# A two-layer graph network: the setup joins the scatter program, two scatter tables for four, and the degree taken from the message stage

## The chip, the cores and the metric

One core of a Trainium2 chip runs the whole program. The metric is the device time of one execution in microseconds, given as the median of several runs. The engines are named as in the profile: PE multiplies matrices, DVE and ACT work elementwise, POOL does little elementwise work here and issues the indirect DMAs, SP issues most plain DMAs.

## The reference, cut to what matters

```python
# layer 0: x [3125, 256], 50000 edges sorted by dst, K [256, 256]
agg = segment_sum(edge_weight[:, None] * x[dst], src, 3125)
h = layernorm(x + relu(agg @ K + bias))
# layer 1
m = relu(concat[h[src], h[dst], edge_attr] @ eW1 + eb1) @ eW2 + eb2
agg = segment_sum(m, dst, 3125)
upd = relu(concat[h, agg] @ nW1 + nb1) @ nW2 + nb2
h1 = (h + upd, normalized by row) * gamma + beta
out = layernorm(h1 + h)    # layernorm: no gamma, beta
```

eW2 is applied after the segment sum, so eb2 must be added once per edge: the number of edges of each node, its degree, times eb2.

## The kernel before

The 50,000 edges are padded to 392 tiles of 128, the nodes to 3,200 in 25 blocks of 128 and 5 groups of 5 blocks. The edges are sorted by dst, so that the edges of a tile lie in a narrow window of nodes on that side; on the src side they lie anywhere.

**Setup (lines 271 to 511), a block of its own.** SP loads the index tables and x, transposed, in 25 pieces of 128 KB; PE computes x·K block by block (L394) with two slots of PSUM; ACT copies each block out (L364) and POOL stores it to `xk_scratch` (L378). ACT and SP fill four tables in DRAM, 3,328 KB each, one with the bias and three with zeros (L356, L341). POOL sets M to zero (L373). DVE makes the constants (L423 to L428), looks whether the edges are narrow enough for the fast program (`bad`, L463), and from dst makes a base node for each window (`mbase`). After that DVE and PE count the degree of each node by one-hots of dst in bf16 (L501, L503, L405), and SP stores it to `deg_scratch` (L345).

**Scatter stage (`neighbour_fast`, L560).** Of the 392 tiles 188 go by matrix: their weights are collected in M [128, 25·768] by PE (L732) and added by DVE (L648), turned by PE and copied by DVE (`turned`, L656), and multiplied with the first 768 rows of x·K (L769); ACT copies the sums into `aggd` (`block_sum`, L705). The other 204 tiles go by scatter. Per four tiles (k), SP loads the src row and four windows of 32 rows of `xk_scratch` (L598); DVE makes `hot`, `same`, the duplicates and the indices (L613 to L630); PE multiplies; ACT copies the 128x1024 messages (L701); and POOL issues one indirect DMA per tile that adds 128 rows of 256 into a table (L797). Scatter i goes to table i mod 4 and waits until scatter i−4 has landed. The messages and the indices have 12 slots, so that DVE's index computation for k waits until the four scatters of k−3 have landed.

**Node stage (about L1019 to L1175).** Per group of five blocks SP loads the four tables (`part`, L1144), DVE adds them and `aggd` (L1051, L1054) and normalizes; PE turns h (L1096) and multiplies it with the two halves of eW1 (L1106), which gives A and B in DRAM.

**Message stage (`message_sum`).** For each tile POOL gathers A by src (L1261). PE multiplies the picks and the edge attributes `lhs` with B's window and eW1 `rhs` (L1379); DVE adds the gathered rows (`join`, L1283); ACT does the relu (L1344); PE sums by dst (L1390) and turns; DVE adds into `sumT` (L1301), at a column that it reads into a register. The picks are made by ACT from the row of dst, one instruction per window of 64 nodes, four tiles long in the first 256 tiles, two in the others (132 windows). The order on each engine is the order in which the Python loops write it.

**Final stage.** Chunks of four blocks: PE applies eW2 (`ps_f`), DVE adds degree·eb2 (`aT`), PE and ACT run the update, and DVE and POOL normalize. Each chunk loads the degree, repeated over the partitions.

Of the kernel before, what the change touches and what calls it, by code (L numbers as in the profile page):

```python
# [26 lines left out]
F32 = mybir.dt.float32  # L27
BF16 = mybir.dt.bfloat16
# [11 lines left out]
TABLES = 4  # L40
# [9 lines left out]
def build(nc, a, out, n_nodes, n_tiles):  # L50
# [46 lines left out]
    P1 = 36  # L97
# [15 lines left out]
    deg_d = nc.dram_tensor("deg_scratch", (1, NP), F32, kind="Internal").ap()  # L113
# [5 lines left out]
    with ctx:  # L119
# [62 lines left out]
        half = sb(ctx, "half", [P, BPI])  # L182

# [11 lines left out]
        nw1 = sb(ctx, "nw1", [P, 4, HID])  # L195
        w2 = sb(ctx, "w2", [P, 4, D])
        eb2 = sb(ctx, "eb2", [P, 2])
        nw2 = sb(ctx, "nw2", [P, 4, D])
        nb1 = sb(ctx, "nb1", [P, 4])
        gam = sb(ctx, "gam", [P, D])  # L200
        bet = sb(ctx, "bet", [P, D])
        nb2 = sb(ctx, "nb2", [P, D])


# [12 lines left out]
        zero = sb(first_layer, "zero", [P, D])  # L217
# [17 lines left out]
        s_digit = sem("s_digit")  # L235
        s_cnt = sem("s_cnt")
        s_deg = sem("s_deg")
# [11 lines left out]
        s_xt = sems("s_xt", BPI)  # L249
# [29 lines left out]
        DB = 14  # L279

        st = ExitStack()
        with st:
            it_i = sb(st, "it_i", [P, KC], I32)
            ip_i = sb(st, "ip_i", [P, 1], I32)
            ones = sb(st, "ones", [P, P])
            dci = sb(st, "dci", [P, n_tiles], I32)
            chk = sb(st, "chk", [QT, 4, P], I32)
            real = sb(st, "real", [QT, 4, P])
            mn = sb(st, "mn", [QT, 4])
            mx = sb(st, "mx", [QT, 4])  # L290
            wfirst = sb(st, "wfirst", [QT, 4])
            sfirst = sb(st, "sfirst", [QT, 4])
            dfirst = sb(st, "dfirst", [QT, 4])
            wide = sb(st, "wide", [QT, 6])
            reach = sb(st, "reach", [QT, 3])
            odd = sb(st, "odd", [QT, 7, 4])
            bad = sb(st, "bad", [QT, 1])
            fast = sb(st, "fast", [P, 1])
            many = sb(st, "many", [P, 1])
            far = sb(st, "far", [P, 1])  # L300
            relD = sb(st, "relD", [P, ND])
            src_i = sb(st, "src_i", [P, ND], I32)
            src_h = sb(st, "src_h", [P, ND])
            lo = sb(st, "lo", [P, n_tiles], BF16)
            hi = sb(st, "hi", [P, n_tiles], BF16)
            iotab = sb(st, "iotab", [P, W], BF16)
            lohot = sb(st, "lohot", [P, 2, DB, W], BF16)
            hihot = sb(st, "hihot", [P, 2, DB, NK], BF16)
            degc = sb(st, "degc", [W, NK])
            degr = sb(st, "degr", [NK, W])  # L310
            kw = sb(st, "kw", [P, 2, D])
            xt = sb(st, "xt", [P, BPI, 2, P])
            xo = sb(st, "xo", [P, BPI, D])
            lo_i = sb(st, "lo_i", [P, n_tiles], I32)
            hi_i = sb(st, "hi_i", [P, n_tiles], I32)
            ps_x = pb(st, "ps_x", [P, 2, 512])
            ps_b = pb(st, "ps_b", [P, 512])
            ps_c = pb(st, "ps_c", [P, 512])
            ps_d = pb(st, "ps_d", [P, 512])
            ps_t = pb(st, "ps_t", [P, 512])  # L320

            with nc.Block() as block:  # L322
                @block.sync
                def _(sp):
                    xT = a["xT"].rearrange("(c p) n -> p c n", p=P)

                    def body(i, start, end):
                        for s in range(BPI):
                            if not start:
                                sp.wait_ge(s_xmm, i * BPI + (s + 1 - BPI))  # L330
                            sp.dma_start(xt[:, s, :, :], xT[:, :, bass.ds(i * NPI + s * P, P)]).then_inc(s_xt[s], 16)

                    sp.dma_start(kw[:, :, :], a["K"].rearrange("(c p) n -> p c n", p=P)).then_inc(s_kw, 16)
                    sp.dma_start(chk[:, :, :], a["dst_row"].rearrange("o (p g e) -> (o p) g e", g=4, e=P)).then_inc(s_chk, 16)
                    sp.dma_start(dci[:, :], a["dst_col"]).then_inc(s_dst, 16)
                    sp.dma_start(sci[:, :], a["src_col"]).then_inc(s_src, 16)
                    sp.dma_start(w_c[:, :], a["w_col"]).then_inc(s_w, 16)
                    over_blocks(sp, body)
                    sp.wait_ge(s_zero, 1)
                    for r in range(TABLES // 2, TABLES):  # L340
                        sp.dma_start(table[r].rearrange("(p n) c -> p n c", p=P),  # L341
                                     zero[:, None, :].broadcast_to([P, TR // P, D])).then_inc(s_tables[r], 16)
                    sp.wait_ge(s_w, 16)
                    sp.wait_ge(s_deg, 2)
                    sp.dma_start(deg_d.rearrange("o (k r) -> (o k) r", r=W), degr[:, :]).then_inc(s_chk, 16)  # L345
                    sp.wait_ge(s_chk, 32)
# [1339 lines left out]
```

## Time and profile before

| | us |
|---|---|
| median of 3 runs | 1431.23 (1424.85 to 1433.01) |
| profiled execution | 1437.34, its span 1435.6 |
| setup | 0 to 106 |
| first scatter to the end of the stage | 122.6 to 524 |
| node stage | 524 to 660 |
| message stage | 660 to 1245 |
| final stage | 1245 to 1436 |

| engine | busy us | share of the span |
|---|---|---|
| PE | 1173.3 | 82% |
| DVE | 827.9 | 58% |
| POOL | 813.2 | 57% |
| ACT | 610.8 | 43% |

The shares are means over five stages that have different limits; what a change in one stage is worth has to be read from the rows of that stage. Times in rows are counted from the start of the span. A row of a timeline gives the start, the duration, the engine, the line and, in brackets, the idle time of the engine ahead of it with what ended it.

### The profile page before, as it was taken

What the parts mean: (1) busy time and instruction counts of PE and PEld (TensorE: products, weight loads), DVE (VectorE), ACT (ScalarE), POOL (GpSimd) and SP (SyncE); (2) the same over time, 40 slices, a digit from 0 to 9 for tenths busy, and PEclk for the clock granted to TensorE, in tenths of its full rate; (3) what the DMA queues carried; (4) which work ended last, traced back from release to release, by engine and by line L of the source; (5) the groups of instructions that cost most, each with busy time, mean ns of one, the idle gap of its engine ahead of it and who ended that gap; (6) DMA issues with size and microseconds to landing.
All of it is one profiled execution on the core that took longest, in us unless ns stands there. A gap on an engine that the chain in (4) does not pass through costs nothing. (4 is left out here: it accounts for less than half of the span.)

```text
span 1435.6 us, 20865 instructions
## 1 busy us (share of the span) xinstructions
PE 1173.3 (82%) x4757; PEld 534.2 (37%) x4757; DVE 827.9 (58%) x2329; ACT 610.8 (43%) x1354; POOL 813.2 (57%) x695
## 2 busy tenths in 40 slices
PE   5546767868798928895999999979988888699996
PEld 3443433323366613342222222222233333255554
DVE  7687767868854526544555555635555555323345
ACT  1104554544422202233666666646766776311000
POOL 6104888877887722335777777746766664023222
PEclk9756787877999968997999999989999999899998
DMA  9806888787887758887999999979899999212210
GB/s 323 274 1 125 127 127 124 117 149 118 125 126 112 102 118 273 288 279 221 304 286 273 271 272 267 284 231 268 251 272 261 267 259 239 67 58 68 72 39 31
DMA packets 171855, 268.00 MB, mean 187 GB/s; under 512 B 22844, under 2 KB 107325, under 8 KB 171724
## 3 DMA queue, kind: packets, MB, share of 16 engines
q0 software_dynamic: 62832, 136.02, 43.1%
q1 hardware_dynamic: 102060, 123.62, 30.1%
q10 hardware_dynamic: 6832, 6.95, 1.4%
q8 instruction: 42, 0.69, 0.2%
q14 instruction: 89, 0.73, 0.2%
HBM read 199.97 MB, written 66.52 MB: 186 GB/s over the span
## 5 line engine op out<-in xcount | busy, mean ns | idle before, releaser
L1261 POOL DMA_INDIRECT gat_ma<-A_scratch,sci x392 | 374.5, 955 | 178.8 <-issue 97.5
L1379 PE MATMUL ps_p_ma<-rhs_ma,lhs_ma 128*128 128x512 f32 x784 | 407.2, 629 | 55.7 <-DMA lhs_ma<-in_eaT 34.8
L797 POOL DMA_INDIRECT table_scratch<-msg_q,idx_q x204 | 318.2, 1560 | 145.8 <-ACT msg_q L701 85.0
L1344 ACT ACTIVATE gat_ma<-gat_ma 128x512 f32<-128x512 f32 x392 | 240.7, 622 | 165.3 <-DVE gat_ma L1283 165.2
L1283 DVE TENSOR_TENSOR gat_ma<-ps_p_ma,gat_ma 128x512 f32<-128x512 f32 x392 | 259.0, 680 | 10.2 <-PE ps_p_ma L1379 9.8
L1379 PEld LDWEIGHTS ps_p_ma<-rhs_ma,lhs_ma 128*128 128x128 f32 x784 | 124.2, 191 | 294.2 <-DVE gat_ma L1283 137.7
L732 PE MATMUL ps_k_d<-kr_d,lw_d 128*128 128x250 f32 (+3 forms) x376 | 160.9, 551 | 69.9 <-DVE M L648 35.5
L1301 DVE TENSOR_TENSOR sumT<-ps_t_ma,sumT 128x128 f32 x264 | 75.0, 284 | 134.9 <-PE ps_t_ma L1398 132.2
L732 PEld LDWEIGHTS ps_k_d<-kr_d,lw_d 128*128 128x128 f32 x376 | 76.8, 236 | 136.7 <-issue 90.9
L1390 PE MATMUL ps_a_ma<-gat_ma,hot_ma 128*32 128x512 f32 x784 | 104.6, 606 | 1.9 <-ACT gat_ma L1344 1.9
L680 ACT ACTIVATE sq_d<-iotaK,nlo 128x128 f32<-128x128 f32 x188 | 74.0, 394 | 57.8 <-PEq L322 57.8
L1330 ACT ACTIVATE sq_ma<-drow_ma,nwin 64x512 f32<-64x512 int32 (+1 forms) x132 | 79.7, 604 | 38.8 <-DMA drow_ma<-in_dst_row 38.6
L1277 DVE TENSOR_TENSOR hot_ma<-iota,relS 128x128 f32<-128x128 f32 x98 | 27.8, 285 | 107.1 <-PE ps_a_ma L1390 107.0
L1526 ACT ACTIVATE uT<-ps_z,nb 128x512 f32<-128x512 f32 (+1 forms) x28 | 18.0, 641 | 163.7 <-PE ps_z L1497 163.7
L769 PE MATMUL ps_g_d<-xkd,mt_d 128*128 128x256 f32 x300 | 77.9, 399 | 11.5 <-ACT aggd L705 7.4
L701 ACT COPY msg_q<-ps_m_q 128x1024 f32<-128x1024 f32 x51 | 51.7, 1013 | 83.5 <-PE ps_m_q L751 81.4
L637 DVE TENSOR_SCALAR kr_d<-iotaK,key,w_c 128x250 f32<-128x250 f32 (+3 forms) x188 | 82.5, 458 | 0.0
L1614 POOL TENSOR_TENSOR rstd<-vare,half 128x4 f32<-128x4 f32 (+1 forms) x14 | 14.5, 1034 | 115.2 <-DVE vare L1560 115.2
L1039 POOL TENSOR_TENSOR bo<-bo,eb 128x512 f32<-128x512 f32 x25 | 34.3, 1373 | 75.0 <-ACT bo L1134 75.0
L615 DVE TENSOR_SCALAR same_q<-srow_q,src_c,w_c 128x128 f32<-128x128 int32 x204 | 76.6, 376 | 0.0
L687 ACT ACTIVATE lw_d<-sq_d 128x128 f32<-128x128 f32 x188 | 56.2, 299 | 43.6 <-PE ps_k_d L732 43.5
L617 DVE SCALAR_TENSOR_TENSOR junk_q<-srow_q,src_c,tri 128x128 f32<-128x128 int32 x204 | 70.6, 346 | 0.0
(150 smaller groups left out, 1475.8 us busy)
## 6 DMA issues: line engine op xcount, KB each, us to landing
rhs_ma<-B_scratch SPq DMA_DIRECT2D x132, 128.0 KB, 6.4
srow_q<-in_src_row SPq DMA_DIRECT2D x51, 256.0 KB, 3.9
part<-table_scratch SPq DMA_DIRECT2D x20, 640.0 KB, 6.2
drow_ma<-in_dst_row SPq DMA_DIRECT2D x98, 128.0 KB
lhs_ma<-in_eaT SPq DMA_DIRECT2D x98, 128.0 KB, 6.5
table_scratch<-zero SPq DMA_DIRECT2D x2, 3328.0 KB, 19.8
win_q<-xk_scratch SPq DMA_DIRECT2D x204, 32.0 KB
A_scratch<-ao SPq DMA_DIRECT2D x25, 256.0 KB, 3.6
```

Of the source, the lines that this page charges most:

```text
L615: dve.tensor_scalar(same[:, r, j, :], srow[:, r, j, :], src_c[:, t:t + 1], w_c[:, t:t + 1], ALU.is_equal, ALU.mult).then_inc(q_hot, 1)
L637: dve.tensor_scalar(kr[:, t % 4, 0:n], iotaK[:, 0:n], key[:, t:t + 1], w_c[:, t:t + 1], ALU.is_equal, ALU.mult).then_inc(d_kr, 1)
L732: pe.matmul(ps_k[:, g % 2, 0:n], lw[:, t % 4, :], kr[:, t % 4, 0:n], start=t == dense_tiles[g][0], stop=t == dense_tiles[g][-1]).then_inc( ...
L769: pe.matmul(ps_g[:, 0:D], mt[:, u % 3, z * P:(z + 1) * P], xkd[:, c, :], start=c == 0, stop=c == KT - 1).then_inc(d_gm, 1)
L797: pool.indirect_dma_start(table[i % TABLES][:, :], bass.IndirectOffsetOnAxis(ap=idx[:, s:s + 1], axis=0), msg[:, s, :], None, compute_op=A ...
L1261: pool.indirect_dma_start(gat[:, t % NGAT, :], None, A_d[:, :], bass.IndirectOffsetOnAxis(ap=sci[:, t:t + 1], axis=0)).then_inc(m_gat[t % ...
L1283: dve.tensor_tensor(gat[:, t % NGAT, :], ps_p[:, t % 4, :], gat[:, t % NGAT, :], ALU.add).then_inc(m_join, 1)
L1301: dve.tensor_tensor(cols, ps_t[:, o % 2, :].rearrange("p (q n) -> p q n", n=P)[:, :, j * SW:(j + 1) * SW], cols, ALU.add).then_inc(m_add, 1)
L1330: act.activation(sq[:, b % 2, 0:n * P].rearrange("p (j e) -> p j e", e=P), drow[:, q:q + n, :], ACT.Square, bias=nwin[0:W, t:t + 1]).then_ ...
L1344: act.activation(gat[:, t % NGAT, :], gat[:, t % NGAT, :], ACT.Relu).then_inc(m_relu, 1)
L1379: pe.matmul(ps_p[:, t % 4, :], lhs[:, t % (4 * NQ), :], rhs[:, b % 4, :], start=True, stop=True).then_inc(m_prod, 1)
L1390: pe.matmul(ps_a[j * SW:(j + 1) * SW, o % 2, :], hot[:, t % (4 * NQ), :], gat[:, t % NGAT, :], start=r == 0, stop=r == len(sum_tiles[4 * o ...
```

## The change

- The setup is part of `neighbour_fast`: no block border between. PE first does the two small products of the check (`bad`, `dst_c`), then x·K with four slots of PSUM. x comes in five pieces of 640 KB with two slots, and the product is stored in five pieces of 640 KB by POOL, from `aggd`, where ACT copies it. SP loads the first src rows before it waits for these stores.
- TABLES is 2. Both tables start at zero and are filled by ACT's queue from a zeroed part of M, in pieces of 13 KB. The bias is added in `block_sum`. The node stage loads two tables per group.
- M is set to zero by DVE (13 of 25 blocks) and ACT (12).
- The one-hot count of the degree is gone. ACT's picks in the message stage also sum along their rows (`accum_out`); per batch of 32 windows (the last two of 24 and 12) DVE halves and transposes the counts (`fix`), SP stores them (`cnt_store`, 8 KB) and loads them repeated over all partitions (`cnt_load`, 1 MB), and DVE adds each window's 64 values into `deg` at a column read into a register (`degree`): 120 windows two per step, 12 after all else.
- The dense tiles are spread over steps 8 to 131 of the scatter stage, instead of 0 to 143. `same` is one instruction for four tiles, without the weight, which a new instruction puts into `hot`. `turned` goes from DVE to ACT, `block_sum` from ACT to DVE.
- The final stage has no loads of the degree.

```diff
-TABLES = 4
+TABLES = 2
-    P1 = 36
+    P1 = 33
+    DSTART = 8
+    FILL = 2
+        FW = TR // P // FILL * D
+                        for r in range(TABLES):
+                            act.dma_start(table[r].rearrange("(p a n) c -> p a (n c)", p=P, a=FILL),
+                                          zeros[:, None, :].broadcast_to([P, FILL, FW])).then_inc(s_tables[r], 16)
-                    pool.memset(M[:, :, :], 0.0).then_inc(s_m, 1)
+                        dve.memset(M[:, 0:ZF, :], 0.0).then_inc(s_zero, 1)
+                        dve.memset(M[:, ZF:ZV, :], 0.0)
+                            if b % 2 and ZV + b // 2 < NB:
+                                act.copy(M[:, ZV + b // 2, :], M[:, 0, :]).then_inc(s_m, 1)
+                        rows(0)
+                        rows(1)
+                        sp.wait_ge(m_tab0, 3)
+                        for g in range(NI):
+                            sp.wait_ge(s_xst[g], 16)
-            dense_at.setdefault(t * SUB1 // ND, []).append(t)
+            dense_at.setdefault(DSTART + t * (SUB1 - DSTART) // ND, []).append(t)
+        batches = [(0, 32), (32, 64), (64, 96), (96, 120), (120, NBW)]
+            first = win_tiles[b1 - 1][0]
+            fix_at.setdefault(first - 3, []).append(m)
+            cst_at.setdefault(min((first + 16) // 4, QT), []).append(m)
+            cld_at.setdefault(min((first + 16) // 4 + 1, QT), []).append(m)
+            for b in range(b0, b1):
+                deg_at.setdefault(min(first + 12 + (b - b0) // 2, n_tiles), []).append(b)
+                        dve.memset(cnt[:, :], 0.0).then_inc(m_cnt, 1)
+                            dve.memset(deg[:, :], 0.0)
                             dve.memset(sumT[:, :, :], 0.0).then_inc(m_tab, 1)
+                            at = dve.value_load(mbase_i[0:1, win_tiles[b][0]:win_tiles[b][0] + 1], min_val=0, max_val=NP - W)
+                            if i == 0:
+                                dve.wait_ge(m_cld[m % 2], 16 * (m // 2) + 16)
+                            if b:
+                                dve.wait_ge(m_deg, b)
+                            cols = deg[:, bass.ds(at, W)]
+                            dve.tensor_tensor(cols, cntb[:, m % 2, i, :], cols, ALU.add).then_inc(m_deg, 1)
-                                           ACT.Relu, bias=1.0, scale=-1.0).then_inc(m_pick, n)
+                                           ACT.Relu, bias=1.0, scale=-1.0,
+                                           accum_out=cnt[:, slot[b]:slot[b] + 1]).then_inc(m_pick, n)
```

The order on PE at the start, before (`ps_x` is the product, `s_xcp` counts ACT's copies of it):

```order
L394 MATMUL ps_x<-kw,xt 128x256 [waits s_xt0,s_kw]
L394 MATMUL ps_x<-kw,xt 128x256
L394 MATMUL ps_x<-kw,xt 128x256 [waits s_xt1]
L394 MATMUL ps_x<-kw,xt 128x256
L394 MATMUL ps_x<-kw,xt 128x256 [waits s_xcp,s_xt2]
```

and after (L656 and L658 are the check, which stood behind all of the product):

```order
L656 MATMUL ps_p_q<-bad,ones 128x1 [waits s_bad]
L658 MATMUL ps_g_d<-dst_c,ones 128x392 [waits s_bad]
L651 MATMUL ps_m_q<-kw,xt 128x256 [waits s_xt0,s_kw]
L651 MATMUL ps_m_q<-kw,xt 128x256 x7
L651 MATMUL ps_m_q<-kw,xt 128x256 [waits s_xcp]
```

The check now waits for DVE (`s_bad`) ahead of the product.

The order on POOL at the first scatters, before (`q_add0` to `q_add11` are raised when a scatter has landed):

```order
L797 DMA table0_scratch<-msg_q,idx_q 3328x256 [waits s_tables0,q_idx,q_msgc]
L797 DMA table1_scratch<-msg_q,idx_q 3328x256 [waits s_tables1]
L797 DMA table2_scratch<-msg_q,idx_q 3328x256 [waits s_tables2]
L797 DMA table3_scratch<-msg_q,idx_q 3328x256 [waits s_tables3]
L797 DMA table0_scratch<-msg_q,idx_q 3328x256 [waits q_add0,q_idx,q_msgc]
L797 DMA table1_scratch<-msg_q,idx_q 3328x256 [waits q_add1]
```

and after:

```order
L744 DMA table0_scratch<-msg_q,idx_q 3328x256 [waits s_tables0,q_idx,q_msgc]
L744 DMA table1_scratch<-msg_q,idx_q 3328x256 [waits s_tables1]
L744 DMA table0_scratch<-msg_q,idx_q 3328x256 [waits q_add0]
L744 DMA table1_scratch<-msg_q,idx_q 3328x256 [waits q_add1]
L744 DMA table0_scratch<-msg_q,idx_q 3328x256 [waits q_add2,q_idx,q_msgc]
L744 DMA table1_scratch<-msg_q,idx_q 3328x256 [waits q_add3]
```

The third scatter now waits for the first, where the fifth did.

The order on DVE in the message stage at tile 136, before (`gat_ma` are the joins, `hot_ma` the one-hots by dst, `pack_i` the columns of `sumT`):

```order
L1283 TENSOR_TENSOR gat_ma<-ps_p_ma,gat_ma 128x512 [waits m_gat16,m_prod]
L1277 TENSOR_TENSOR hot_ma<-iota,relS 128x128 [waits m_sum]
L1283 TENSOR_TENSOR gat_ma<-ps_p_ma,gat_ma 128x512 [waits m_gat17,m_prod]
L1283 TENSOR_TENSOR gat_ma<-ps_p_ma,gat_ma 128x512 [waits m_gat18,m_prod]
L1289 TENSOR_LOAD pack_i
```

and after:

```order
L1280 TENSOR_TENSOR gat_ma<-ps_p_ma,gat_ma 128x512 [waits m_gat16,m_prod]
L1274 TENSOR_TENSOR hot_ma<-iota,relS 128x128 [waits m_sum]
L1314 TENSOR_LOAD mbase_i
L1314 ISA x2
L1320 ISA [waits m_cld0]
L1320 TENSOR_TENSOR deg<-cntb_ma,deg 128x64
L1314 TENSOR_LOAD mbase_i
L1314 ISA x2
L1320 ISA [waits m_deg]
L1320 TENSOR_TENSOR deg<-cntb_ma,deg 128x64
L1280 TENSOR_TENSOR gat_ma<-ps_p_ma,gat_ma 128x512 [waits m_gat17,m_prod]
```

Between two joins there are now two register loads and two additions, and the first of a batch waits for the load of the counts (`m_cld0`).

## Rows read from the trace of the kernel before

**Rows 1.** Windows: the stage, busy us (instructions) of each engine, clock, DMA share, GB/s.
```profile
106.65:524.10 417.45, 313.64 (x1642) 175.98 (x1642) 278.36 (x1115) 167.38 (x503) 318.25 (x204) 0.84 0.78 118
...
660.00:1245.00 585.00, 525.91 (x1832) 168.23 (x1832) 328.44 (x755) 378.02 (x722) 374.54 (x392) 0.97 0.93 255
```

**Rows 2.** Timeline of POOL: memset of M, then scatters.
```profile
1.69 16.09 POOL L373 MEMSET M<- 128x19200 f32 x1
...
122.59 1.69 POOL L797 DMA_INDIRECT table_scratch<-msg_q,idx_q  x1 [72.79 <-ACT msg_q L701]
...
135.75 1.54 POOL L797 DMA_INDIRECT table_scratch<-msg_q,idx_q  x1 [0.30 <-issue]
...
202.71 1.63 POOL L797 DMA_INDIRECT table_scratch<-msg_q,idx_q  x1 [0.31 <-issue]
...
292.28 1.74 POOL L797 DMA_INDIRECT table_scratch<-msg_q,idx_q  x1 [0.30 <-DMA table_scratch<-msg_q,idx_q]
...
301.20 1.54 POOL L797 DMA_INDIRECT table_scratch<-msg_q,idx_q  x1 [1.58 <-DMA table_scratch<-msg_q,idx_q]
...
512.31 1.54 POOL L797 DMA_INDIRECT table_scratch<-msg_q,idx_q  x1 [0.30 <-issue]
```

**Rows 3.** Timeline of DVE in the setup.
```profile
1.74 16.34 DVE L425 CAST iotaK<-it_i 128x400 f32<-128x400 int32 x1
...
47.00 0.16 DVE L480 TENSOR_SCALAR fast<-ps_c 128x1 f32<-128x1 f32 x1 [19.98 <-PE ps_c L399]
...
104.67 0.22 DVE L508 COPY degr<-ps_t 50x64 f32<-50x64 f32 x1 [0.39 <-PE ps_t L409]
```

**Rows 4.** Timeline of SP's DMA issues: the first window loads.
```profile
108.66 3.64 SPq L598 DMA_DIRECT2D win_q<-xk_scratch  x4
```

**Rows 5.** The page's rate of the DMA queues in 40 slices of 35.9 us.
```profile
GB/s 323 274 1 125 127 127 124 117 149 118 125 126 112 102 118 273 288 279 221 304 286 273 271 272 267 284 231 268 251 272 261 267 259 239 67 58 68 72 39 31
```

**Rows 6.** DVE's index computation L630: its engine's idle time by what ended it, us, times.
```profile
  DMA table_scratch<-msg_q,idx_q: 39.0, 19
```

**Rows 7.** Timeline of DVE: three of these 19, first and last among them.
```profile
139.93 0.16 DVE L630 TENSOR_TENSOR idx_q<-jump_q,src_c 128x4 int32<-128x4 f32 x1 [0.57 <-DMA table_scratch<-msg_q,idx_q]
...
206.57 0.16 DVE L630 TENSOR_TENSOR idx_q<-jump_q,src_c 128x4 int32<-128x4 f32 x1 [1.13 <-DMA table_scratch<-msg_q,idx_q]
...
301.06 0.16 DVE L630 TENSOR_TENSOR idx_q<-jump_q,src_c 128x4 int32<-128x4 f32 x1 [3.80 <-DMA table_scratch<-msg_q,idx_q]
```

**Rows 8.** Timeline of PE at two group borders of the node stage.
```profile
576.69 0.44 PE L1096 MATMUL ps_th<-ident,h 128*128 128x128 f32 x2 [2.64 <-DVE h L1082]
576.97 3.36 PE L1106 MATMUL ps_ab<-wa,hT 128*128 128x512 f32 x4
...
594.25 1.88 PE L1106 MATMUL ps_ab<-wa,hT 128*128 128x512 f32 x4
...
600.53 0.44 PE L1096 MATMUL ps_th<-ident,h 128*128 128x128 f32 x2 [2.68 <-DVE h L1082]
```

**Rows 9.** Timeline of DVE: additions of table parts at the node stage's start.
```profile
532.91 1.49 DVE L1051 TENSOR_TENSOR acc<-part,acc 128x1280 f32<-128x1280 f32 x1 [0.46 <-DMA part<-table_scratch]
534.79 1.49 DVE L1051 TENSOR_TENSOR acc<-part,acc 128x1280 f32<-128x1280 f32 x1 [0.39 <-DMA part<-table_scratch]
```

**Rows 10.** Timeline of DVE: the memset of `sumT`, and additions into it at the end.
```profile
662.76 10.72 DVE L1267 MEMSET sumT<- 128x12800 f32 x1 [21.72 <-issue]
...
1241.72 0.29 DVE L1301 TENSOR_TENSOR sumT<-ps_t_ma,sumT 128x128 f32 x1 [0.27 <-DVE sumT L1301]
1242.62 0.29 DVE L1301 TENSOR_TENSOR sumT<-ps_t_ma,sumT 128x128 f32 x1 [0.61 <-DVE sumT L1301]
```

**Rows 11.** Windows of the message stage: three periods of eight tiles, two of four.
```profile
806.14:838.69 32.55, 31.57 (x109) 9.45 (x109) 18.48 (x43) 22.03 (x39) 22.90 (x24) 1.00 0.99 270
1106.39:1117.67 11.28, 10.69 (x41) 3.80 (x40) 6.95 (x19) 8.26 (x18) 7.62 (x8) 1.00 0.94 272
```

**Rows 12.** Timeline of PE while the weights of the final stage are loaded.
```profile
950.20 5.49 PE L1379 MATMUL ps_p_ma<-rhs_ma,lhs_ma 128*128 128x512 f32 x6 [8.21 <-DMA lhs_ma<-in_eaT]
```

More of the change, by code:

```diff
@@ L547, in build, with window_tables, step @@
         q_add = sems("q_add", 12)
+        def window_tables(dve, s_tab, more):
+            seq = [0]
+            def step(ins):
+                seq[0] += 1
+                ins.then_inc(s_tab, 1)
+                dve.wait_ge(s_tab, seq[0])
+            step(dve.tensor_scalar(base[:, :], base[:, :], float(W), None, ALU.add))
+            step(dve.tensor_copy(base_i[:, :], base[:, :]))
+            more(step)
+            return seq[0]
         NQD = (n_tiles - ND) // 4
@@ L592, in _ @@
                                          .broadcast_to([P, 4, P])).then_inc(q_srow[k % 2], 16)
+                        rows(0)
[3 more added lines that the diff above has]
+                            sp.wait_ge(s_xst[g], 16)
+                        for k in range(NQD):
+                            t = ND + 4 * k
+                            if k >= 2:
+                                rows(k)
                             for j in range(4):
@@ L606, in _, with step @@
                     def _(dve):
+                        done = [0]
+                        def step(ins):
+                            done[0] += 1
+                            ins.then_inc(s_const, 1)
+                            dve.wait_ge(s_const, done[0])
+                        dve.memset(M[:, 0:ZF, :], 0.0).then_inc(s_zero, 1)
+                        dve.memset(ones[:, :], 1.0)
+                        dve.memset(wide[:, 0:1], 10.0)
+                        dve.wait_ge(s_iota, 2)
+                        dve.tensor_copy(iota[:, :], it_i[:, 0:W])
@@ new lines, in _ @@
+                        step(dve.tensor_scalar(first_b[:, :], first_b[:, :], float(NP - W), None, ALU.min))
+                        message_tables(dve, m_tab0, True)
+                        dve.tensor_scalar(relP[:, :], relS[:, ND:n_tiles], far[:, :], None, ALU.add)
+                        step(dve.tensor_tensor(relD[:, DP:ND], dst_c[:, DP:ND], mbase[:, DP:ND], ALU.subtract))
+                        for a0, a1, wd in widths:
+                            rel = relS if a1 <= DP else relD
+                            ins = dve.scalar_tensor_tensor(key[:, a0:a1], src_h[:, a0:a1], float(wd), rel[:, a0:a1], ALU.mult, ALU.add)
@@ L776, in _ @@
                                 dense(t)
-                            if k < NQD and j == 0:
+                            if 0 <= k < NQD and j == 0:
                                 picks(k)
@@ L1254, in _ @@
                                 sp.dma_start(nb2[:, :], a["nb2"].broadcast_to([P, D])).then_inc(f_gb, 16)
+                        for m in cst_at.get(QT, []):
+                            cnt_store(m)
+                        for m in cld_at.get(QT, []):
+                            cnt_load(m)
                     @block.gpsimd
@@ L1313, in _ @@
                                 add(k)
+                            for m in fix_at.get(s, []):
+                                fix(m)
+                            for b in deg_at.get(s, []):
+                                degree(b)
                         for s in sorted(add_at):
@@ L1319, in _ @@
                                     add(k)
+                        for b in deg_at.get(n_tiles, []):
+                            degree(b)
                     @block.scalar
```

513 lines of the change are left out of this document (236 added, 277 removed).

## The prediction

> **What bounds the kernel now.** I first cut the span into its stages. The scatter stage holds 417 of 1436 us and the message stage 585 [rows 1]. In the first, PE is busy 75% and DVE 67%, and POOL 318 us, all of it in 204 indirect DMAs: POOL sets the pace. The first of these starts at 122.59 and the last at 512.31 [rows 2], so one comes every 389.7 / 203 = 1.92 us. Their own work is 1.54 us, with 0.30 from the end of one to the start of the next: 1.845 when nothing else waits. In the message stage PE bounds: busy 526 of 585 us, at a granted clock of 0.97, which is close to the upper of the two levels.
>
> Ahead of that lies the setup. POOL's memset of M takes 16.09 us [rows 2], and a DVE cast beside it shows 16.34 us for 400 elements [rows 3]: DVE gets nothing done until POOL is finished. Later DVE idles 19.98 us until PE, busy with x·K, comes to its check. Then the degree count ends at 104.67 [rows 3], and only behind the block border do the window loads start, at 108.66 [rows 4]. The first scatter comes 13.9 us after those.
>
> **Setup: first scatter from 122.6 to about 58.** The degree count and the border go; what is late next is the stored x·K table, which every window load reads. The DMA queues moved 323 GB/s in the first 35.9 us and 274 in the second [rows 5]. By then the new program has to move two tables (6.6 MB), x (3.3), the stored product (3.3) and about 1 MB of small things: 14.2 MB. At some 300 GB/s that is 47 us if the fills must finish first, and about 30 us for the rest plus half the fills if they yield. From 44, between those, and 13.9 more, the first scatter starts at 58: **−64.6 us**. Bounds: 50 (−73) and 70 (−53); the latter since only two pieces of x are in flight at once and the fills use larger packets. M's zeroing costs DVE 5·768 elements at the memset rate of 10.72 us for 12,800 [rows 10], 3.2 us, hidden behind the loads of x; without that cover it would cost 3.2 us. The check by PE now comes first, so that the DVE idle of 19.98 us goes, but it was not the end of the path and I count nothing for it.
>
> **Scatters: two tables for four.** Scatter i now waits for scatter i−2 to have landed, not i−4. So the pace becomes half of (landing time + restart) wherever that exceeds 1.845 us. The trace of before doesn't show this wait, since with four tables POOL rarely meets it. But it shows landings: 19 times the index computation of DVE stood still until an earlier scatter had landed [rows 6]. The first: landed by 139.93 [rows 7], issued at 135.75 [rows 2], 4.18 us. The last: 301.06 against 292.28, 8.78 us. The smallest: 206.57 against 202.71, 3.86 us. Mean of the 19: 4.95 us. These rows are the waits, and so the late landings; nearest to the mean of all is something between the smallest and their mean, and I take 4.4 us. With a restart of 0.14 us (POOL's row of 301.20 against 301.06) the pace is 4.54 / 2 = 2.27 us, 203 × 2.27 = 460.8 us: **+71 us**. Bounds: 3.86 us gives (4.00 / 2 − 1.92) × 203 = +16; 4.95 gives +127, an end that counts the late ones alone, so for the range I stop at +100.
>
> These rows show 3.9 to 8.8 us from issue to landing. The Trainium skill, page "DMA: Bandwidth & Descriptors", section "Anatomy of one DMA — SWDGE (gpsimd) path", fits 2.0 us plus bytes over 436 GB/s for such a DMA; an estimate by that page of the Trainium skill for 128 KB is 2.3 us, by which the second scatter back would have landed and the term would be nothing. The trace disagrees with that figure, and the measurement decides.
>
> DVE and PE feed POOL. Dense tiles now come at 1.52 instead of 1.31 a step, while the copy of M's turned blocks goes to ACT and four `same` products become one instruction. DVE's 278 us over 204 steps is 1.36 us a step [rows 1]; 0.2 to 0.4 more stays under 2.27. So neither takes over from POOL: nothing.
>
> **Node stage.** Two fewer table loads and adds per group. At the start adds follow each other by 1.9 us [rows 9], so two fewer give −3.8. At each of four group borders PE waits 2.64 to 2.68 us for DVE's h; then the granted clock has fallen, and four matmuls take 3.36 us where they take 1.88 a little later [rows 8]. If DVE is 3 to 4 us earlier, the wait and most of the dear start go: up to 4.1 us a border, and I take 3.6. −3.8 − 4 × 3.6 = **−18 us** (bounds −4, should the remaining loads land no earlier, and −23).
>
> **Message stage.** Four costs, none in the kernel before.
> - Memset: sumT's takes 10.72 us for 12,800 elements and stands ahead of the first join [rows 10]. deg adds 3,200 and cnt little: +2.9 us.
> - Bursts. 120 of 132 windows get their degree by a register load and a 64-element add each, two per step, in four bursts of 16, 16, 16 and 12 steps. What follows a register load is dearer: the add at 1241.72 came 0.55 us after the one ahead, the one at 1242.62, with a load between, 0.90 us [rows 10]. The new add is half as wide, so I take 0.8 (ends 0.55, if the load hides behind the semaphore, and 0.9). A DVE step in the first half is 10.85 / 8 = 1.36 us, of which 18.48 / 32.55 is busy [rows 11]: 0.59 us free. In the second half 0.54 is free. Two additions take 1.6, so each step overruns by 1.0: 16.2 + 17 + 17 + 12.7 = 63 us. Of each burst PE can cover about four steps, 5.4 us, with its four product buffers; behind DVE's join are queued ACT's relu and PE's sums, and past that PE stands. 63 − 22 = +41 us (bounds 11, with 0.55 us each, and 75, with 0.9 and no cover).
> - Last batch: 12 additions behind everything else, 12 × 0.8 = +9.6 (6.6 to 10.8).
> - Five 1 MB loads. The DMA share is 0.99 in steady state [rows 11], so 1 MB at 270 GB/s is 3.7 us. When some 2.5 MB of weights passed on the same queue, PE waited 8.21 us for its lhs [rows 12]: 3.3 us per MB. Also the second to fourth load is issued only a few steps before DVE needs it. Four inside the loop: +10 (0, if the buffers cover them, to 20).
>
> Sum: 2.9 + 41 + 9.6 + 10 = **+63.5 us** (24 to 107). The adds of rows 10 show 0.35 us for a load between. The Trainium skill, same page, section "Latency and other measured facts", puts the floor of such a load at some 600 ns; an estimate by it would make an addition 1.1 us and the bursts about 75 us. The trace shows less, so its value stands.
>
> The final stage no longer loads the degree; DVE waits there for it, but PE runs on: nothing.
>
> **How the numbers follow.** −64.6 + 71 − 18 + 63.5 = +52. The profiled execution took 1437.3 us (span 1435.6), 6.1 above the median: 1437.3 + 52 − 6.1 = **1483 us**. Chance 0.58; its own range 1450 to 1525.
>
> **Rivals.** (1) The other side: a scatter lands, with half the traffic in flight, at or below the smallest row. From 3.55 us down, the wait for i−2 falls inside the two paces of 1.845 and costs nothing: 1483 − 71 = 1412, faster. At 3.86 us it is 1428. For it: two scatters in flight rather than up to four contend less. Against it: all 19 rows are above 3.55. The estimate by the Trainium skill's page "DMA: Bandwidth & Descriptors" would put it here. Chance 0.17, of which 0.11 faster and 0.06 within 0.5%. (2) The degree loads hide (0.55 us each, DMA covered): message term 20.5, 1440 us, for which DVE's idle of 43% speaks, and against it that its free 0.59 us a step is less than one addition. Chance 0.13, mostly still slower. (3) Both: about 1370 to 1385, 0.04. (4) The change doesn't do in the setup what it says: the fills, in packets several times as large as those of x, go first, and the first scatter comes at 80: 1505, 0.08.
>
> The range 1425 to 1530 leaves out (3), the lower part of (1) and a little above. Faster by over 0.5%: 0.11 + 0.04 = 0.15. Within 0.5%, about what a measurement of this kernel can tell from no change: 0.06 + 0.03 = 0.09. Slower: 0.76.
>
> **What would show it.** First scatter near 58; scatters in pairs, with POOL's idle named after the landing of a scatter and not issue; a stage from first to last of about 460 us. Node borders without PE's 2.6 us wait. In the message stage four stretches, at tiles 136, 264, 330 and 378, where PE's idle is released by DVE's gat and DVE is full. The prediction is wrong if scatters keep to 1.9 us, if PE's busy share stays at 97% in these stretches, or if the first scatter comes after 75.

## The result

The changed kernel takes 1527.9 us in the median of 4 runs, against 1432.1 us of the kernel before in the same comparison: 1.066 times as long, 95% interval 1.061 to 1.072. 1483 us were forecast, within 1425 to 1530. The direction and the two main costs were right, the loss was mis-sized: 96 us in place of 52. The time lies 2 us inside the whole range and 3 us above the range that the main case gave itself, 1450 to 1525.

The profiled execution took 1521.5 us (span 1519.6), 84 us more than that of before. The starts of a few instructions divide those 84 us:

| step | before | after | change | forecast |
|---|---|---|---|---|
| start to first scatter | 122.6 | 60.4 | −62.2 | −64.6 |
| first to last scatter | 389.7 | 477.9 | +88.2 | +71 |
| last scatter to the node stage's first instruction on POOL | 11.8 | 11.6 | −0.2 | 0 |
| from there to the message stage's first on DVE | 138.7 | 119.1 | −19.5 | −18 |
| from there to the first join | 11.2 | 17.4 | +6.2 | +2.9 |
| first join to the last sumT addition | 569.2 | 630.9 | +61.7 | +51 |
| additions of deg behind it, to the end of the last | 0 | 9.7 | +9.7 | +9.6 |
| rest | 192.4 | 192.6 | +0.2 | 0 |

**The scatters.** Timeline of POOL after: the first scatters, a stretch in mid-stage and the last. They answer [rows 2].

```profile
60.37 1.74 POOL L744 DMA_INDIRECT table_scratch<-msg_q,idx_q  x1 [11.73 <-ACT msg_q L618]
62.42 1.56 POOL L744 DMA_INDIRECT table_scratch<-msg_q,idx_q  x1 [0.30 <-issue]
67.73 1.55 POOL L744 DMA_INDIRECT table_scratch<-msg_q,idx_q  x1 [3.75 <-DMA table_scratch<-msg_q,idx_q]
...
365.08 1.54 POOL L744 DMA_INDIRECT table_scratch<-msg_q,idx_q  x1 [1.42 <-DMA table_scratch<-msg_q,idx_q]
366.93 1.54 POOL L744 DMA_INDIRECT table_scratch<-msg_q,idx_q  x1 [0.31 <-issue]
369.05 1.54 POOL L744 DMA_INDIRECT table_scratch<-msg_q,idx_q  x1 [0.58 <-DMA table_scratch<-msg_q,idx_q]
371.11 1.54 POOL L744 DMA_INDIRECT table_scratch<-msg_q,idx_q  x1 [0.52 <-DMA table_scratch<-msg_q,idx_q]
373.42 1.54 POOL L744 DMA_INDIRECT table_scratch<-msg_q,idx_q  x1 [0.77 <-DMA table_scratch<-msg_q,idx_q]
...
538.31 1.54 POOL L744 DMA_INDIRECT table_scratch<-msg_q,idx_q  x1 [0.30 <-issue]
```

The idle time in the brackets is named after the landing of a scatter, in pairs at first (365.08 waits, 366.93 doesn't), and one after the other once a late landing has broken the pair (369.05 to 373.42). POOL's waits after, as what waited, for what, us in total, times and the longest:

```profile
POOL table_scratch L744 <- DMA table_scratch<-msg_q,idx_q: 137.4, 139, 4.1
POOL table_scratch L744 <- issue: 20.4, 61, 0.7
POOL table_scratch L744 <- ACT msg_q L618: 14.5, 4, 11.7
```

139 of the 203 later scatters waited for a landing; strict pairs would have been 101.

**The setup.** Timeline of DVE, answering [rows 3], and of SP's issues, answering [rows 4]:

```profile
5.01 0.36 DVE L436 CAST iotaK<-it_i 128x400 f32<-128x400 int32 x1
...
13.03 0.15 DVE L485 TENSOR_SCALAR fast<-ps_p_q 128x1 f32<-128x1 f32 x1
```

```profile
52.69 7.98 SPq L412 DMA_DIRECT2D win_q<-xk_scratch  x8
```

The cast beside which POOL no longer clears M takes 0.36 us instead of 16.34, the check is through at 13 instead of 47, and the window loads, which wait for the stored product, start at 52.7 instead of 108.7. The next rows show what PE waited for ahead of the first scatter: in the kernel before, and then in the changed one, there with POOL's last store of the product.

```profile
114.39 0.66 PE L740 MATMUL ps_p_q<-same_q,hot_q 128*32 128x128 f32 x8 [9.76 <-DVE same_q L615]
```

```profile
47.77 0.87 POOL L733 DMA_DIRECT2D xk_scratch<-aggd  x1 [4.04 <-ACT aggd L590]
...
57.77 1.23 PE L691 MATMUL ps_m_q<-win_q,pick_q 32*128 32x256 f32 x8 [10.50 <-DMA win_q<-xk_scratch]
```

Before, PE waited for DVE's work on the edges; after, that work is done when the windows arrive, and the scatter follows the window loads by 7.7 us instead of 13.9.

**The node stage.** Timeline of PE at two group borders, answering [rows 8]:

```profile
589.04 1.98 PE L1053 MATMUL ps_ab<-wa,hT 128*128 128x512 f32 x4 [0.59 <-ACT hT L1072]
...
608.17 1.98 PE L1053 MATMUL ps_ab<-wa,hT 128*128 128x512 f32 x4 [0.60 <-ACT hT L1072]
```

A group takes 19.1 us, where two borders of before lay 23.8 us apart. The wait for DVE's h and the four matmuls of 3.36 us behind it are gone.

**The message stage.** Timeline of DVE: the memsets ahead of the first join, answering [rows 10], a part of the first burst, the second burst's first addition, and two additions at the end:

```profile
669.82 2.73 DVE L1263 MEMSET deg<- 128x3200 f32 x1 [0.61 <-issue]
675.16 10.72 DVE L1264 MEMSET sumT<- 128x12800 f32 x1 [2.62 <-issue]
...
871.04 0.29 DVE L1274 TENSOR_TENSOR hot_ma<-iota,relS 128x128 f32<-128x128 f32 x1 [3.22 <-PE ps_a_ma L1416]
871.81 0.23 DVE L1320 TENSOR_TENSOR deg<-cntb_ma,deg 128x64 f32 x1 [0.48 <-issue]
872.57 0.23 DVE L1320 TENSOR_TENSOR deg<-cntb_ma,deg 128x64 f32 x1 [0.53 <-DVE deg L1320]
872.71 0.69 DVE L1280 TENSOR_TENSOR gat_ma<-ps_p_ma,gat_ma 128x512 f32<-128x512 f32 x1
...
1076.32 0.23 DVE L1320 TENSOR_TENSOR deg<-cntb_ma,deg 128x64 f32 x1 [10.25 <-DMA cntb_ma<-cnt_scratch]
...
1326.05 0.22 DVE L1320 TENSOR_TENSOR deg<-cntb_ma,deg 128x64 f32 x1 [0.53 <-DVE deg L1320]
1326.80 0.23 DVE L1320 TENSOR_TENSOR deg<-cntb_ma,deg 128x64 f32 x1 [0.52 <-DVE deg L1320]
```

An addition takes 0.75 us from start to start, 0.23 of it work. At 1076.32 DVE stood 10.25 us for the counts. PE's timeline in the two places shows who waits for that:

```profile
873.45 1.12 PE L1405 MATMUL ps_p_ma<-rhs_ma,lhs_ma 128*128 128x512 f32 x2 [1.49 <-DVE gat_ma L1280]
...
877.85 1.13 PE L1405 MATMUL ps_p_ma<-rhs_ma,lhs_ma 128*128 128x512 f32 x2 [1.65 <-DVE gat_ma L1280]
...
1077.96 2.08 PE L1405 MATMUL ps_p_ma<-rhs_ma,lhs_ma 128*128 128x512 f32 x2 [9.86 <-DVE gat_ma L1280]
```

The window of the first burst, in the columns of [rows 11]:

```profile
871.04:914.30 43.26, 32.30 (x90) 9.17 (x89) 25.77 (x74) 21.55 (x42) 21.09 (x22) 0.92 0.68 196
```

PE is busy 75% of it, where it was 97% in [rows 11], and the granted clock is 0.92, where it was 1.00.

All four bursts, before and then after: the sums over the 32 tiles from 136, 264 and 330 and over the last 13, from join to join.

```profile
sum 163.89, PE 145.42 PEld 49.15 DVE 91.73 ACT 109.65 POOL 93.54; mean PE 36.36 PEld 12.29 DVE 22.93 ACT 27.41 POOL 23.39
```

```profile
sum 230.12, PE 165.03 PEld 51.45 DVE 120.60 ACT 115.88 POOL 93.20; mean PE 41.26 PEld 12.86 DVE 30.15 ACT 28.97 POOL 23.30
```

The stretches take 66 us more. PE's own work on the same matmuls grew by 19.6 of them: the granted clock was 1.00 in all four before and 0.94, 0.88, 0.90 and 0.85 after.

### The profile page after: what moved, and what is told of

The parts are those of the page before. It is cut to its first block and busy times, and to the rows that moved or that the text cites. A ratio compares the mean times of both kernels' runs of the same rounds, so it can differ in the third digit from the quotient of the medians.

```text
span 1519.6 us, 20471 instructions
## 1 busy us (share of the span) xinstructions
PE 1184.9 (78%) x4364; PEld 528.5 (35%) x4364; DVE 767.4 (50%) x2288; ACT 648.4 (43%) x1511; POOL 788.4 (52%) x673
## 5 line engine op out<-in xcount | busy, mean ns | idle before, releaser
L1405 PE MATMUL ps_p_ma<-rhs_ma,lhs_ma 128*128 128x512 f32 x784 | 420.9, 644 | 97.4 <-DVE gat_ma L1280 73.0
L670 PE MATMUL ps_k_d<-kr_d,lw_d 128*128 128x250 f32 (+3 forms) x376 | 170.4, 589 | 84.6 <-DVE M L553 38.6
L670 PEld LDWEIGHTS ps_k_d<-kr_d,lw_d 128*128 128x128 f32 x376 | 85.1, 255 | 153.0 <-issue 112.8
L711 PE MATMUL ps_g_d<-xkd,mt_d 128*128 128x256 f32 x300 | 85.2, 425 | 43.1 <-DVE aggd L562 36.7
L531 DVE TENSOR_TENSOR idx_q<-jump_q,src_c 128x4 int32<-128x4 f32 x51 | 8.4, 164 | 147.9 <-DMA table_scratch<-msg_q,idx_q 147.7
L711 PEld LDWEIGHTS ps_g_d<-xkd,mt_d 128*128 128x128 f32 x300 | 57.6, 205 | 66.5 <-DVE aggd L562 34.1
L625 ACT COPY mt_d<-ps_k_d 128x512 f32<-128x512 f32 (+1 forms) x38 | 22.1, 582 | 115.5 <-PE ps_k_d L701 115.5
```

The source lines that it names most:

```text
L670: pe.matmul(ps_k[:, g % 2, 0:n], lw[:, t % 4, :], kr[:, t % 4, 0:n], start=t == dense_tiles[g][0], stop=t == dense_tiles[g][-1]).then_inc( ...
L711: pe.matmul(ps_g[:, 0:D], mt[:, u % 3, z * P:(z + 1) * P], xkd[:, c, :], start=c == 0, stop=c == KT - 1).then_inc(d_gm, 1)
L1405: pe.matmul(ps_p[:, t % 4, :], lhs[:, t % (4 * NQ), :], rhs[:, b % 4, :], start=True, stop=True).then_inc(m_prod, 1)
```

## The experiments

Ten kernels, of which e1 to e9 ran once, each read by its own stages, since the same two-table scatter stage took 478 to 490 us in the seven runs of it that start from the changed kernel. "Scatters" is the first to the last scatter, "message" the first join to the last sumT addition, both in us.

| kernel | time | first scatter | scatters | message | behind it |
|---|---|---|---|---|---|
| before | 1432.1 | 122.6 | 389.7 | 569.2 | 192.4 |
| changed | 1527.9 | 60.4 | 477.9 | 630.9 | 202.3 |
| e1 four tables | 1479.0 | 70.8 | 400.5 | 637.3 | 202.4 |
| e2 three tables | 1464.9 | 66.5 | 408.5 | 634.6 | 202.0 |
| e3 no degree | 1451.1 | 58.5 | 481.3 | 569.4 | 192.5 |
| e4 spread | 1512.9 | 56.9 | 482.2 | 623.6 | 201.8 |
| e5 loads only | 1459.4 | 59.1 | 484.4 | 573.0 | 192.7 |
| e6 no register | 1492.6 | 59.9 | 484.9 | 601.5 | 196.7 |
| e7 placed | 1488.1 | 60.5 | 490.2 | 577.1 | 211.3 |
| e8 fill in 1 KB | 1525.3 | 56.9 | 487.1 | 629.9 | 202.5 |
| e9 before, two tables | 1505.5 | 115.9 | 484.0 | 567.3 | 191.4 |
| e10 mended | 1406.9 | 64.4 | 403.1 | 590.1 | 203.5 |

### Four tables, three tables, and two in the kernel before

```diff
-TABLES = 2
+TABLES = 4          # e1; 3 in e2
+                        for r in range(2, TABLES):    # ACT, behind its copies of the product
+                            fill(r)
```

> The changed kernel with four tables for two; the two extra fills are issued by ACT behind its copies of the product, all else as changed. Theory (the wait for the scatter two back is what the scatter stage lost): first to last scatter falls from 477.9 to about 392 us, first scatter stays within 5 us of 60.4, the node stage gives back 15 to 20 us, total about 1521 - 86 + 20 = 1455 us. Rival (the longer stage comes from the denser matrix tiles or the work moved between DVE and ACT): first to last stays above 450 us and the time above 1500.

> The changed kernel with three tables. Theory: the scatter three back is waited for only where it lands later than 3 x 1.845 = 5.5 us, so first to last falls to 392 to 405 us; the node stage gives back half of what four tables cost, 8 to 10 us; total about 1447 to 1455. Rival (any wait for an earlier scatter costs in proportion to the tables): half way, about 435 us from first to last.

```diff
-TABLES = 4          # e9, in the kernel before
+TABLES = 2
```

> The kernel before with two tables for four, and nothing else. Theory: first to last scatter grows from 389.7 by what the changed kernel lost, to 470 to 485 us; the node stage gets 18 to 20 us shorter (138.7 us from its start to the message stage's first instruction on DVE, to about 119); first scatter stays at about 122, since the fills end long before it; total 1435 + 85 - 20 = 1500. Rival (the denser matrix tiles and the earlier start of the changed kernel make part of its longer stage): first to last below 455 us.

POOL's waits of e2, and then of e9:

```profile
POOL table_scratch L749 <- ACT msg_q L623: 38.0, 13, 18.8
POOL table_scratch L749 <- DMA table_scratch<-msg_q,idx_q: 14.2, 17, 4.5
```

```profile
POOL table_scratch L797 <- DMA table_scratch<-msg_q,idx_q: 141.9, 132, 4.2
```

Two tables alone bring the kernel before from 389.7 to 484.0 us (+94.3), and two more take the changed one from 477.9 to 400.5 (−77.4). The wait for the scatter two back is the loss, and neither the density of the matrix tiles nor the earlier start makes it. Three tables already give 408.5: the cost is not in proportion but falls off where the awaited scatter is three paces of 1.845 back. The rival of e1 holds for a remainder: with four tables 10.8 us of the loss stay; there and in e2 POOL waits for ACT's messages, some 20 and 19 us beyond the first wait, where it was 12 in the kernel before. With two tables that is hidden: 2.8 us beyond the first. The extra fills move the first scatter by 10 and 6 us, more than the 5 that I had allowed. Both whole times were missed: 1479.0 for about 1455 in e1, and in e2 1464.9 for 1447 to 1455, with scatters of 408.5 for 392 to 405. The third table costs the node stage 3 us, not 8 to 10; the fourth costs it 15. e9's whole time was expected at 1500 and came at 1505.5, its first scatter at 115.9 for about 122; its node stage took 122.0 us, so the two loads fewer per group are worth their 17 to 20 us in either kernel.

### Without the degree, and its loads alone

```diff
-                                fix(m)        # e3
-                                cnt_store(m)
-                                cnt_load(m)
-                                degree(b)
```

> The changed kernel with the degree left out behind the picks: no fix, no store and load of counts, no additions (deg stays zero, so that part of the result is left out). Theory (additions on DVE and the loads are the message stage's whole loss): from the first join to the last sumT addition the time falls from 630.9 to about 570 us, the tail of 9.7 us goes, total about 1521 - 61 - 10 = 1450. Rival (picks that also sum along rows, or the memsets, or what the scatter stage left in the queues slow the stage): it stays above 600 us.

e5 takes out `degree(b)` alone.

> The changed kernel with counts fixed, stored and loaded as changed, but without the 132 additions (deg stays zero, so that part of the result is left out). Splits what e4 left: theory A (additions take DVE's turn just where joins are due, loads cost little): first join to last sumT addition within 6 us of the 569.4 of e3. Theory B (the loads of 1 MB on SP's queue and the DMA share of 0.99 delay lhs and rhs): 10 to 20 us above that.

e3 gives 569.4, which is what the kernel before takes: all of the stage's loss lies in what stands behind the picks, and the picks that also sum along their rows cost nothing that shows. e5 gives 573.0: fixing, storing and loading the counts costs 3.6 us when DVE doesn't wait for them. Theory A held and B fell; the 10 us that I forecast for traffic on a queue with a DMA share of 0.99 were not paid as traffic. What the loads cost when DVE does wait for them shows in its waits, in the changed kernel, e4 and e6:

```profile
DVE deg L1320 <- DMA cntb_ma<-cnt_scratch: 22.2, 3, 10.3
```

```profile
DVE deg L1320 <- DMA cntb_ma<-cnt_scratch: 23.0, 4, 10.1
```

```profile
DVE deg L1319 <- DMA cntb_ma<-cnt_scratch: 30.4, 4, 15.5
```

### The additions spread, without registers, and placed

```diff
-                deg_at.setdefault(min(first + 12 + (b - b0) // 2, n_tiles), []).append(b)
+                deg_at.setdefault(min(first + 12 + int((b - b0) * (4, 2, 1.5, 0.5, 0.5)[m]), n_tiles), []).append(b)
```

> The changed kernel with the same 132 additions and loads, but the additions of a batch are spread over the steps till the next batch: one per four steps, one per two, one per one and a half, and the last 24 as before. Theory (it is the burst: two additions of 0.75 us in a step that leaves DVE 0.54 to 0.59 us): three of four bursts vanish, first join to last sumT addition falls from 630.9 to about 590 us, total about 1480. Rival (each addition costs wherever it stands, by its wait and register load in the order of DVE): the stage stays within 10 us of 631.

It missed: 623.6 instead of about 590, which is within the 10 us of 631 that the rival had. Three bursts were gone, and most of the loss was not. Of the 54 us over e3, 23.0 are DVE's waits for the counts, which spreading leaves as they were. The rest is the additions. The stretch of tiles 200 to 256 has no load to wait for and 14 additions, one per four steps: it took 86.6 us, against 78.0 in e3, 0.6 us for each addition, on an engine that is idle for 43% of the time. Timelines of DVE and of PE in e4 show where:

```profile
887.03 0.29 DVE L1274 TENSOR_TENSOR hot_ma<-iota,relS 128x128 f32<-128x128 f32 x1 [3.50 <-PE ps_a_ma L1416]
887.78 0.23 DVE L1320 TENSOR_TENSOR deg<-cntb_ma,deg 128x64 f32 x1 [0.47 <-issue]
887.93 1.28 DVE L1280 TENSOR_TENSOR gat_ma<-ps_p_ma,gat_ma 128x512 f32<-128x512 f32 x2
```

```profile
888.67 1.13 PE L1405 MATMUL ps_p_ma<-rhs_ma,lhs_ma 128*128 128x512 f32 x2 [0.71 <-DVE gat_ma L1280]
```

DVE's idle time stands ahead of `hot`, which waits until PE has used an old one. Behind it stand joins that are already due. An addition between the two delays them, and PE waits 0.71 us for a join; that its product buffers are full by then is how I read this wait.

```diff
-                            at = dve.value_load(mbase_i[0:1, win_tiles[b][0]:win_tiles[b][0] + 1], min_val=0, max_val=NP - W)   # e6
-                            cols = deg[:, bass.ds(at, W)]
+                            cols = deg[:, 23 * b:23 * b + W]
```

> The changed kernel with all loads and additions, at columns known ahead instead of read into a register (the degree lands in other columns, so that part of the result is left out). An addition came every 0.75 us with the register load; theory: 0.50 us without (0.23 of its own and 0.27 from its end to the next start, by the semaphore), so the four bursts of 120 additions shorten the stage from 630.9 by 25 to 30 us to about 603, the tail of 9.7 us becomes about 6.5. Rival (the additions cost by their waits for the loads and the joins behind them, not by the register): within 8 us of 631.

The stage shortens by 29.4 us to 601.5, as expected, and the 9.7 us at the end to 3.5 (6.5 expected). Timeline of DVE in e6: one burst step has its two additions in one row,

```profile
882.25 0.48 DVE L1319 TENSOR_TENSOR deg<-cntb_ma,deg 128x64 f32<-128x64 f32 x2
882.64 0.69 DVE L1280 TENSOR_TENSOR gat_ma<-ps_p_ma,gat_ma 128x512 f32<-128x512 f32 x1
```

0.39 us from the first of them to the join, where the two of the changed kernel took 0.9. I had expected 0.50 per addition and it is about 0.2: once no register is loaded, the wait for the addition before goes as well. That the stage still met its number is luck: DVE reaches the loads earlier and waits 30.4 us for them instead of 22.2. These waits are nearly all of the 32 us by which e6 stays above e3.

```diff
                             join(s)
+                            if s % 8 == 0 and s < TA:
+                                some(4)               # up to four additions that are ready
                             if s % 4 == 0 and s + 8 < n_tiles:
                                 hots(s + 8)
                             for k in add_at.get(s, []):
+                                if k % 4 == 0:
+                                    some(1 if s < TA else 2)
```

> The changed kernel with the same 132 additions, put just ahead of the instructions before which DVE idles: four ahead of each second `hot` (idle 3.2 us per eight tiles), one or two ahead of the first sumT addition of a group (idle 1.5 or 2.15 us); the counts are loaded in nine pieces of at most 0.5 MB, 20 tiles ahead of the first use. Theory (DVE's idle is free only ahead of the instruction that waits, since the joins stand behind it in DVE's order; e4 put additions behind the wait): first join to last sumT addition near 575 us, tail 15 to 18 us (20 additions are left over), total about 1521 - 55 + 7 = 1473. Rival (an addition costs some 0.4 us wherever it stands): 615 us or more.

577.1 us: with the same 132 additions and register loads the stage is 7.7 us over e3 instead of 61.5. Two things changed: the counts come earlier, and DVE's wait for them is gone from the trace (22.2 us in the changed kernel, 23.0 in e4); and the additions have other places. The places alone show in tiles 200 to 256, where nothing waits for counts in either: 78.1 us with 16 additions, against 86.6 with 14 in e4 and 78.0 with none in e3. Timeline of DVE in e7:

```profile
838.65 0.23 DVE L1327 TENSOR_TENSOR deg<-cntb_ma,deg 128x64 f32 x1 [0.52 <-DVE deg L1327]
840.12 0.29 DVE L1281 TENSOR_TENSOR hot_ma<-iota,relS 128x128 f32<-128x128 f32 x1 [1.24 <-PE ps_a_ma L1433]
840.33 1.28 DVE L1287 TENSOR_TENSOR gat_ma<-ps_p_ma,gat_ma 128x512 f32<-128x512 f32 x2
...
850.96 0.29 DVE L1281 TENSOR_TENSOR hot_ma<-iota,relS 128x128 f32<-128x128 f32 x1 [3.23 <-PE ps_a_ma L1433]
```

`hot` comes at 840.12 with additions ahead of it and at 850.96 without, 10.84 us apart, which is the period of [rows 11]: the additions have eaten only idle time. And PE's wait for the joins, in e3, the changed kernel, e4 and e7:

```profile
PE ps_p_ma L1405 <- DVE gat_ma L1280: 21.7, 67, 1.6
```

```profile
PE ps_p_ma L1405 <- DVE gat_ma L1280: 73.0, 85, 9.9
```

```profile
PE ps_p_ma L1405 <- DVE gat_ma L1280: 82.1, 99, 8.9
```

```profile
PE ps_p_ma L1422 <- DVE gat_ma L1287: 21.8, 65, 2.3
```

The additions that are left over stand behind everything, and make "behind it" 19 us longer than in e3. The whole time, 1488.1, is 15 over what was expected, 12 of it in the scatter stage of that run.

### The fills in small pieces

```diff
-    FILL = 2
+    FILL = 26
```

> The changed kernel with the table fills in pieces of 1 KB instead of 13 KB, as they were. Theory (the fills share the queues with the loads of x by packets, and larger pieces take x's turn): the x loads land earlier and the first scatter moves from 60.4 to 52 to 57 us, the rest unchanged. Rival (pieces of 13 KB finish the fills sooner at a higher rate, small ones block the queues): first scatter at 65 or later.

Inconclusive: the first scatter came at 56.9, the upper edge of what the theory had, but e4, with large pieces, has 56.9 too, and the others 58.5 to 60.5. The rival, 65 or later, falls. The size of the pieces decides nothing that one execution can show.

### The three mendings together

```diff
-TABLES = 2
+TABLES = 3
-                                    some(1 if s < TA else 2)
+                                    some(1 if s < TA else 3)
-                            dve.memset(deg[:, :], 0.0)      # ahead of the first join
+                            if s == 16:
+                                dve.memset(deg[:, :], 0.0).then_inc(m_deg, 1)
```

> The changed kernel with three tables and the additions of e7 at their places, three instead of two ahead of a group's sumT addition in the second half, eleven smaller pieces at shorter distance, and deg's memset moved from ahead of the first join to a place where DVE idles. Theory (the three costs add up and each has its own mending): first to last scatter about 408, from the last scatter to the first join about 148, first join to last sumT addition about 578, tail about 205 us; with the first scatter at 66 that is 1407 us, faster than the kernel before by some 28 us. Rival (the mendings give one another's gain back, since PE's queue of products and SP's loads are shared): 1425 or more.

1406.9 us, 0.981 times the kernel before (0.976 to 0.985): faster than both, though by less than 2% against the kernel before. Scatters (403.1) and the way to the first join (149.3) are as expected, the message stage takes 590.1, 12 us more than expected; PE's waits for the joins stay low there (23.6 us). Most of what made it longer is one place, where the weights of the final stage are loaded, as in [rows 12]: PE waits 15.9 us there, and 7.1 in e7.

```profile
899.20 3.66 PE L1422 MATMUL ps_p_ma<-rhs_ma,lhs_ma 128*128 128x512 f32 x4 [15.94 <-ACT lhs_ma L1381]
```

 The changed kernel's setup and its degree from the picks, with one table more and the additions elsewhere, turn a loss of 96 us into a gain of 28.

## Why the prediction was right, and where it was off

- **Setup, −62.2 for −64.6.** The stored product was next, as forecast, and the first scatter came at 60.4 for 58. That the number fits so well is luck: the sum had the window loads at 44 and 13.9 us from there to the scatter, and 52.7 and 7.7 were measured, so that an error of +8.7 and one of −6.2 nearly cancel. The 13.9 held DVE's work on the edges, which the change moves ahead of the loads. A term was also added up wrong: 7.6 MB and half the fills are 10.9 MB, 36 us at 300 GB/s, not 30. Fills that go first (rival 4) would have put it at 80.
- **Scatters, +88.2 for +71.** The mechanism was right (e1, e2, e9), the size too small; the bound of +100 held. The failed step is the division of a mean landing by two. The trace gives the landing of 170 of the 204 scatters, counted from the start of the issue:

```profile
DMA to landing us min/median/max: 3.5/3.9/7.1
```

  Over all 204, from the updates of each scatter's semaphore, the mean is 4.16 us, and POOL starts again 0.27 us after a landing at the earliest. That is 4.43 for the forecast's 4.54, and its half, 203 times, makes 449 us: +60. But a scatter starts at the later of two times, 1.845 us after the one ahead or 0.27 after the landing of the one two back. Reckoned so, one by one, the same landings make 465 us, 15 more: late landings count in full while early ones give nothing back below two paces. The last 13 us are other waits. The kernel before has as many (the same reckoning with four back gives 376 of its 389.7), and the forecast, which set a bare 460.8 against 389.7, left them out on one side.
- **Rival 1, a scatter that lands in time, fell.** In the stretch shown above, DVE's index computation, released by a landing as in [rows 7], starts at 368.91, and the scatter it waited for at 365.08: 3.83 us, the smallest of the 43 such rows, where it was 3.86 before. With two scatters in flight instead of up to four the mean landing did fall, from about 4.4 to 4.16 us, but not far enough: to cost nothing it had to stay below 3.42 us, two paces less the restart, and none of the 170 did. The Trainium skill's fit (page "DMA: Bandwidth & Descriptors", section "Anatomy of one DMA — SWDGE (gpsimd) path"), by which an estimate was 2.3 us, is off for these DMAs in both kernels.

```profile
368.91 0.17 DVE L531 TENSOR_TENSOR idx_q<-jump_q,src_c 128x4 int32<-128x4 f32 x1 [5.61 <-DMA table_scratch<-msg_q,idx_q]
```

- **Node stage, −19.5 for −18.** As forecast: 3.3 us at the start for 3.8, the rest from the wait and the dear start together. The granted clock over the four dear matmuls of [rows 8] at 576.97 was 0.54, and 1.00 at 594.25.
- **Memsets, +6.2 for +2.9.** The work is 2.73 us, as taken from the rate of sumT's. I left out what stands between the memsets: 0.61 and 2.62 us of issue, in which DVE does nothing.
- **Message stage, +61.7 for +51.** Four bursts at 63 us, less 22 that PE's four buffers were to cover, and 10 for the loads. The steps that failed are the price of the loads and a term that is missing. The loads cost no traffic (e5: 3.6 us) but a late arrival: DVE waited 22.2 us for them in three places, and right behind these PE stood 9.86, 9.35 and 5.13 us. The missing term is the clock: PE's work in the four stretches took 19.6 us more at the lower granted clock. The stretches took 13.7, 17.9, 18.1 and 16.6 us more than before, 66 in all, of which 4 came back between them. The 63 without cover is near that by chance, since the 66 hold the waits for the loads and the clock. The first burst, which no load held up, has 4.0 us of clock in its 13.7, and the other 9.7 are near the 10.8 that the forecast gives it with cover. So the total does not show that nothing was covered; for additions that stand alone e4 does show little cover, 0.6 us paid of 0.75. The bounds of this sum are 20.5 to 108.7 by its own terms, not 24 to 107.
- **An addition, 0.75 for 0.8, and the end, +9.7 for +9.6.** Right. Without the register load and its wait the stage is 29.4 us shorter, though the waits for the counts are 8 us longer (e6). The Trainium skill's floor of some 600 ns for such a load (the same page, section "Latency and other measured facts") is above what the rows show here: 0.75 us in all, with 0.23 of work, and 0.30 for the load itself (ns, least, median and most):

```profile
L1314 DVEq TENSOR_LOAD <-mbase_i x132: 297/305/318, 871.1 to 1326.1; - x132
```

- **Rival 2, hidden additions, fell, for its reason and for another.** DVE had 43% of idle time, and e7 shows that it does hide nearly all of them. What decides is not how much idle there is but ahead of which instruction it stands.

## What to carry to other kernels

Count how many transfers must be in flight to cover one landing at the issuer's pace: here 3.9 us in the median and 0.27 to start again, against 1.845, so that two targets are too few, three nearly enough, and the fourth buys 8 us and costs 19 in fills and sums (e1 and e2). A mean over the targets is too kind, since early landings give nothing back. An engine that works in order has its idle time ahead of one instruction; here extra work was nearly free ahead of that and cost 0.6 us of 0.75 behind it, where what stood behind was due. A load that an engine waits for is priced by its late arrival, not by its bytes, and by what the granted clock of the engine that stands behind it loses.

## What the runs showed that was not expected

- Spreading work evenly over an engine that is idle 43% of the time saved 7 us of 61.5; moving it ahead of two waits, with the counts loaded earlier, saved 54.
- Without the register load an addition of 64 columns came to about 0.2 us in a burst, from 0.75: the load costs more than its own time, since the wait for the addition before is then not hidden.
- A sum along the rows (`accum_out`) on 132 activations of ACT adds an instruction of 0.19 us to each, and added nothing to the message stage: 569.4 us with it, 569.2 without.
